# A graph and mixture-of-experts layer: the send of routed rows and what follows it stand at later places in the order of work

## The diff under test

In GpSimd's order the send moves from 13.5 to 22 sums past the pair's end. "table" (DVE, PE) moves from 14.5 to 13.5, which places it next to "start". SyncE's wait for the sent rows ("landed") moves from 20 to 29, the first position of the loads ("fetch") from 20.5 to 29.5, and the pair's first expert block from 28 to 36. What each step does is the same.

```diff
-ROUTE = (("x2", 0), ("norm", 1), ("turn", 5), ("logits", 7), ("rank", 10.5), ("start", 12.5), ("send", 13.5), ("table", 14.5), ("landed", 20))
+ROUTE = (("x2", 0), ("norm", 1), ("turn", 5), ("logits", 7), ("rank", 10.5), ("start", 12.5), ("table", 13.5), ("send", 22), ("landed", 29))
...
-        pos = max(end + 28, pos)
+        pos = max(end + 36, pos)
...
-                at.append((max(pos - 12, end + 20.5), 8, "fetch", k, 0))
+                at.append((max(pos - 12, end + 29.5), 8, "fetch", k, 0))
```

## The computation

```python
# x: 3125 x 256, 50,000 edges; 8 heads; 8 experts of 256 -> 512 -> 256, two per row
xn = layernorm(x)
gathered = edge_weight[:, None] * xn[dst]
gnn = relu(segment_sum(gathered, src, 3125) @ w_gnn)
mix = linear_attention(xn, wq, bq, wk, bk, wv, bv, wo, bo)    # heads of 32
x = x + gnn + mix
z = layernorm(layernorm(x)) * gamma + beta
top_vals, top_idx = top_k(z @ Wr + br, 2)
w = softmax(top_vals)
y = sum over the two experts e of w_e * (gelu(z @ W1[e] + b1[e]) @ W2[e] + b2[e])
return x + y
```

## Where the time went without the edit

| what | value |
|---|---|
| median of 3 runs | 1235.57 us (1232.36 to 1237.15) |
| profiled execution: its time, its span | 1230.4 us, 1228.5 us |
| PE, DVE, POOL busy | 71%, 54%, 50% of the span |
| granted TensorE clock, mean | 0.815 |
| chain that ended last | PE 36%, issue 20%, DVE 15%, DMA 14%, POOL 12% |
| of it, gathers landing in `rows` / issued by POOL | 10% / 7% |
| last of the 50 sends starts | 1115.9 us |
| PE matmuls of line 1021 (4 for a slot) from 1117 us to the end | 80 |

### Its profile

The page is one execution under the profiler, slowest core; times in us unless marked ns, Lnnn a source line. Parts: engine busy times, 40 slices in busy tenths (PEclk is TensorE's granted clock), DMA queues, the critical chain, the costliest instruction groups (busy, mean ns, idle before and its releaser), DMA issues.

```text
span 1228.5 us, 14893 instructions
## 1 busy us (share of the span) xinstructions
PE 873.4 (71%) x4316; PEld 672.3 (55%) x4316; DVE 665.4 (54%) x1845; ACT 235.8 (19%) x550; POOL 617.9 (50%) x571
## 2 busy tenths in 40 slices
PE   2237756299993467787778686878788695867995
PEld 1125545289972345565556464655656473645774
DVE  5699999747673754544535254443536263543221
ACT  1113300035531100021212021111112020211442
POOL 0000000277774353757576775767676767741333
PEclk9559976599997665689879778787879698986998
DMA  5101120285566231425344443434353544433332
GB/s 153 62 13 31 36 107 1 57 240 142 137 173 215 63 94 55 137 68 117 90 125 103 120 120 88 117 78 125 101 126 96 123 108 111 110 71 74 50 55 35
DMA packets 81314, 120.56 MB, mean 98 GB/s; under 512 B 16594, under 2 KB 62273, under 8 KB 81237
## 3 DMA queue, kind: packets, MB, share of 16 engines
q0 software_dynamic: 36064, 72.86, 25.0%
q1 hardware_dynamic: 42340, 44.72, 12.0%
q10 hardware_dynamic: 2832, 2.03, 0.7%
HBM read 90.96 MB, written 28.55 MB: 97 GB/s over the span
## 4 chain that ended last, share of the span: by engine, by line
PE 36%; issue 20%; DVE 15%; DMA 14%; POOL 12%; ACT 1%; SPq 1%; POOLq 0%; DVEq 0%; ACTq 0%
DMA rows<-table,slot_col 10%; PE bank L899 10%; POOL rows L696 7%; DVE fields L1135 4%; PE bank L912 4%; DMA x_in<-in_x 3%; POOL out L715 2%; PE bank L1000 2%; DVE hot_lane L1126 2%; POOL routed L705 2%; PE bank L909 2%; DVE seen L1084 2%; PE bank L1021 2%; PE bank L1002 2%; PE bank L1001 2%
## 5 line engine op out<-in xcount | busy, mean ns | idle before, releaser
L696 POOL DMA_INDIRECT rows<-table,slot_col x450 | 463.0, 1029 | 380.5 <-DVEq L1173 234.7
L899 PE MATMUL bank<-rows,onehot 128*125 128x256 f32 x900 | 316.0, 463 | 156.4 <-DMA rows<-table,slot_col 155.7
L899 PEld LDWEIGHTS bank<-rows,onehot 128*125 128x125 f32 x900 | 180.0, 227 | 214.8 <-DMA rows<-table,slot_col 144.8
L715 POOL DMA_INDIRECT out<-y,x_blk x56 | 90.2, 1611 | 92.6 <-DMA out<-y,x_blk 52.1
L705 POOL DMA_INDIRECT routed<-z,to_row x50 | 62.2, 1243 | 131.6 <-issue 121.9
L1188 DVE TENSOR_TENSOR onehot<-lane_row,slot_row 128x750 f32<-128x750 f32 x75 | 70.0, 933 | 51.3 <-PE bank L899 50.1
L1380 DVE TENSOR_TENSOR x_l<-bank,x_h 128x256 fp32r<-128x256 f32 x56 | 23.5, 420 | 119.1 <-ACT x_h L806 119.1
L1021 PE MATMUL bank<-w2h,h_h 128*128 x224 | 73.6, 329 | 0.0
L1190 DVE TENSOR_TENSOR onehot<-onehot,slot_w 128x750 f32<-128x750 f32 x75 | 70.6, 941 | 2.6
L1135 DVE TENSOR_TENSOR fields<-mask,vals 128x600 bf16<-128x600 bf16 x102 | 70.7, 764 | 0.0
L1383 DVE TENSOR_TENSOR h_l<-bank,h_h 128x512 fp32r<-128x512 f32 x56 | 38.6, 689 | 57.8 <-ACT h_h L816 57.4
(11 more groups left out here) (243 smaller groups left out, 1520.6 us busy)
## 6 DMA issues: line engine op xcount, KB each, us to landing
x_blk<-routed SPq DMA_DIRECT2D x56, 129.0 KB, 3.1
rows<-table,slot_col POOLq DMA_INDIRECT x450, 3.3
w2l<-in_L_ffn_W SPq DMA_DIRECT2D x8, 512.0 KB, 11.3
w1l<-in_L_ffn_W SPq DMA_DIRECT2D x8, 512.0 KB, 10.2
table<-g_out SPq DMA_DIRECT2D x25, 125.0 KB
extra<-zeros SPq DMA_DIRECT2D x8, 390.6 KB
x_keep<-in_x SPq DMA_DIRECT2D x25, 125.0 KB
extra_in<-extra SPq DMA_DIRECT2D x25, 125.0 KB
```

The source lines that it names most:

```text
L696: pool.indirect_dma_start(rows[:, x_ % RING, :], None, table, bass.IndirectOffsetOnAxis(ap=slot_col[:, x_ // C, x_ % C:x_ % C + 1], axis=0))\
L715: pool.indirect_dma_start(out, bass.IndirectOffsetOnAxis(ap=x_blk[:, k % XBUF, D + 1:ROW].bitcast(I32), axis=0), y[:, k % YBUF, :], None, ...
L899: pe.matmul(agg[t % 2][0:T, :], onehot[:, (i * parts_of(0) + part) % 2, x_ % PER_PAIR % PART, :], rows[:, x_ % RING, :], start=c == 0, sto ...
```

## Measured

Run time went down by 5.4%.

| | median | runs |
|---|---|---|
| before | 1233.96 us | 1219.53 to 1237.15, 4 runs |
| after | 1162.2 us | 1154.21 to 1167.66, 4 runs |

The ratio is 0.9458, with a 95% interval of 0.9413 to 0.9503: 72 us less. The profiled execution took 1163.52 us, its span is 1161.6 us.

What follows compares the result with a forecast made beforehand. It took GpSimd's gather stream, held up before the sends, to set the middle stage's pace. Of 88 us of wait 72 return, less about 7 us in the tail: net gain 65 us, so 1170 us, range 1140 to 1208.

Steps and rivals of the forecast that it cites:

- GpSimd's stream of gathers sets the pace of the middle: Middle stage: TensorE idles 118.8 us on gathered rows, while GpSimd's one real wait, 88 us, stands before the sends.
- The forecast from gathers, sends and gives: Middle stage, GpSimd's work alone with issue: 36 gathers, 4 sends and about 3.7 gives make 61 us a pair.
- The 72 us that it gave for a pair before: Middle stage before the change: a pair takes 680 / 342 x 36 = 72 us.
- 57 us a pair without its wait: TensorE in the middle stage: 317 sums, (619 - 119) / 317 x 36 = 57 us a pair, less than GpSimd's 61.
- 8.5 gathers, 11 us, cover the wait: GpSimd's order: 8.5 more gathers at 1.32 us go ahead of the sends, 11 us against a 9.2 us wait.
- 72 of 88 us come back: GpSimd's wait before sends: 72 of 88 us count; engines still meet at buffers, the last pair's send lacks covering gathers.
- One or two slots slip into the tail, about 7 us: After the last sum: expert blocks start 8 sums later, so one or two of 56 slots slip, costing about 7 us.
- The net: Whole kernel: a net gain of 65 us, so 1170 us.
- The strongest way to the other side: the wait moves to the gives, and three or four slots slip: GpSimd's gives and the tail: the gain is eaten, time about 1245 us; any slower result had chance 0.04.

## Afterwards

### Why the prediction held, and which of its terms were off

The main cause of the gain is the place of the sends, by which GpSimd stores rows into the experts' lists, in GpSimd's order. Before, GpSimd came to them while VectorE had not yet written the rows' places, and stood there: 131.6 us over the kernel, of which 25.9 us are left (15 us of either are the usual 0.3 us ahead of each of 50 sends). Every gather of table rows behind them stood too, and TensorE had to wait for these rows. With the send moved and nothing else, the kernel took 1151.7 us against 1228.0 us; with the send put back in the changed kernel it took 1236.2 us, and the wait was 139.7 us again; with the send half way it took 1183.3 us.

- *GpSimd's stream of gathers sets the pace of the middle.* Right. With the wait gone, GpSimd went from one transfer to the next with 0.30 us between them, and a pair of 36 gathers took 61.9 us where it had taken 68.6. The forecast from gathers, sends and gives (GpSimd's adding of an expert's result to the output) alone was 61 us. The 72 us that it gave for a pair before came from a stretch that holds the early pairs too, with waits of up to 16.8 us and fewer gathers between them. TensorE was given as 57 us a pair without its wait; that counted some 20 us behind the last sum, without which it is about 54 us. In the changed kernel's steady stage, 528.0 to 1016.5 us, it is (488.5 - 79.6) / 287 x 36 = 51 us (79.6 us of waiting for rows, 287 sums, which are TensorE's products with the rows of one gather). It had room either way.
- *8.5 gathers, 11 us, cover the wait.* Right: the waits of the steady pairs were 4.9 to 10.0 us, and after the change all but the first of these pairs (2.7 us) show only the 0.3 us of issue. With the send half way, 4.5 gathers or 5.9 us later than before, 1.4 to 4.0 us of wait stayed in six of these nine pairs and 6.6 us in the first.
- *72 of 88 us come back.* Right in kind, and the size was off. The 88 us were counted from 420 us on, just behind the first pair's wait of 19.5 us; in the whole stage of gathers the idle time before sends fell by 99.9 us. Of that, 23.0 us came back as another wait: in the early pairs GpSimd now runs into a full ring of 12 buffers, and waits for TensorE's sums to free one. The steady stage shows none of it, since a gather there had 0.305 us of idle time before and after. In sum the time from the first to the last gather fell by 79.2 us.
- *One or two slots slip into the tail, about 7 us.* The slip was right, one slot (a block of 128 routed rows; 22 after the last sum in place of 21), and it cost 3.9 us from the last sum to the end. But from the last gather's start to the end it is 146.1 us against 135.8 us, 10.3 us more. The forecast had no term for the other 6.4 us: the last sum now starts 10.6 us behind the last gather, where it was 4.2 us, as TensorE had 7 sums left to start when the last gather started, in place of 3. Neither part of the change does that alone: it was 5.7 us with the send put back and the blocks late, and 5.4 us with the send alone moved. Why it takes both stays open.
- *The net.* 79.2 less 10.3 in the tail and 2.0 us of later start is 66.9 us, the difference of the two spans. Medians differ by 71.8 us, against 65 us forecast. The gain and the loss were both forecast too low and partly cancelled, so part of the closeness of the net is luck.
- *The strongest way to the other side: the wait moves to the gives, and three or four slots slip.* It did not come: the idle time before gives in the gather stage went from 10.1 to 9.7 us, and one slot slipped.

The moved loads and expert blocks were no part of the gain. With them and without the moved send the kernel was 0.67% slower than before (0.40 to 0.93%), 8.2 us; without them and with the moved send it was 1151.7 us, about 10 us below the changed kernel, whose ratio interval it just touches. What they could have spared TensorE, the wait for a block's rows, was 4.8 us in the whole run without them. Since the small step "table" of VectorE and TensorE and SyncE's wait for the sent rows moved along with them, the price of the blocks alone was not measured apart; the tail, 137.6 against 146.1 us, is where most of it shows.

The granted TensorE clock is not the cause. Its mean rose from 0.815 to 0.857 between the two profiled executions. Much of that lies in the first 240 us, 0.77 against 0.89, and there it bought nothing: the gathers began at 238.0 and at 240.0 us. One run of the kernel before took 1228.9 us at 0.854, one run of the changed kernel took 1160.9 us at 0.825, and with the send alone moved the profiled execution took 1151.7 us at 0.838.

### What to carry to other kernels

Where one engine issues both a stream that sets the pace and an odd transfer that waits for a long chain elsewhere, the place of the odd one in that engine's order is worth up to its wait (here 105.7 us of wait went and some 72 us of time): count how long the engine stands before it, divide by the time of one item of the stream, and move it that many items later. How far to move it is read from the trace twice, by the wait that is left and by what comes too late behind it; here the consumers of the sent rows had room, and moving them along only cost time at the end. A wait taken away early in a kernel may come back as the next limit (here a full ring), so only what stayed away in the steady stage counted in full here.

### What the runs showed of the hardware

GpSimd did nothing else while its next transfer waited. Behind the wait of 9.19 us before one pair's sends, the next gather started 0.30 us after the last send, with no wait of its own. The Trainium skill says the same in "PSUM — Partial Sum Buffer", section "Engine vs sequencer instructions": the queues of ScalarE, VectorE and GpSimd are strictly first in, first out. The trace agrees, by that 9.19 us.

What an indirect transfer costs GpSimd hardly depends on the run: gathers of 128 rows have a median of 0.95 us and sends of 125 rows one of 1.19 us, in all five profiles, with 0.30 us between two of them. Single ones take longer (before, the mean gather was 1.03 us and the longest 1.81 us). The gathers land 3.3 us after issue (median), before and after the change, though GpSimd stopped far less for its sends after it. So the stream's pace is that of the issue, 1.25 us for the median gather and 1.3 us for the mean one, and not of the landing.
